# A token tower on one core: the closing of the second batch and the end of the first, reordered among the products of the last stage

**Trace summary.** The page is one execution under the profiler, slowest core; times in us unless marked ns, Lnnn a source line. Parts: engine busy times, 40 slices in busy tenths (PEclk is TensorE's granted clock), DMA queues, the critical chain, the costliest instruction groups (busy, mean ns, idle before and its releaser), DMA issues. The chain is left out here.

```text
span 639.2 us, 6219 instructions
## 1 busy us (share of the span) xinstructions
PE 457.6 (72%) x1814; PEld 173.0 (27%) x1814; DVE 566.3 (89%) x520; ACT 327.5 (51%) x446; POOL 449.9 (70%) x215
## 2 busy tenths in 40 slices
PE   4588857866675777666767767666698538879975
PEld 2355212222221222122222212122253213233422
DVE  5668878999999999999998999999998999698592
ACT  1477785665476467557544953766645321321201
POOL 5533649969768976986797699669767527447752
PEclk9799898897879788899867989996888656989978
DMA  7605839857857995696599569657857575083000
GB/s 121 76 1 144 188 104 248 204 145 190 206 133 195 191 206 145 186 207 163 150 201 206 148 182 200 171 136 194 204 131 198 148 171 126 1 196 85 1 17 17
DMA packets 30869, 94.84 MB, mean 148 GB/s; under 512 B 6016, under 2 KB 8064, under 8 KB 30720
## 3 DMA queue, kind: packets, MB, share of 16 engines
q1 hardware_dynamic: 30336, 94.05, 60.5%
q0 software_dynamic: 512, 0.53, 2.2%
HBM read 80.93 MB, written 5.24 MB: 135 GB/s over the span
## 5 line engine op out<-in xcount | busy, mean ns | idle before, releaser
L635 POOL TENSOR_TENSOR arena<-arena 128x1024 f32<-128x1024 f32 x128 | 302.4, 2369 | 97.1 <-DVE arena L1295 95.3
L1295 DVE TENSOR_TENSOR_SCAN arena<-arena,u 128x1024 f32<-128x1024 f32 x128 | 292.5, 2285 | 16.1 <-ACT arena L940 6.0
L940 ACT ACTIVATE arena<-arena,a_cur 128x1024 f32<-128x1024 f32 x126 | 143.9, 1148 | 125.8 <-DMA arena<-dl_hbm 125.0
L1663 PE MATMUL u<-stack,sel 128*128 128x512 f32 x248 | 109.4, 526 | 121.0 <-DVE arena L1295 118.7
L1281 DVE TENSOR_TENSOR u<-u,arena 128x1024 f32<-128x1024 f32 x128 | 154.7, 1209 | 5.1 <-PE u L1663 3.0
L1663 PEld LDWEIGHTS u<-stack,sel 128*128 128x128 f32 x248 | 44.3, 216 | 226.7 <-DVE arena L1295 205.0
L1638 PE MATMUL y<-arena,cst 128*32 128x512 f32 x512 | 83.6, 732 | 5.8 <-POOL arena L635 5.8
L1834 PE MATMUL u<-arena 128*64 128x512 f32 x256 | 62.7, 634 | 3.5 <-DVE arena L1411 3.5
L663 POOL TENSOR_TENSOR arena<-arena 128x1024 f32<-128x1024 f32 x12 | 28.4, 2375 | 21.0 <-PE u L1834 20.9
L663 POOL TENSOR_TENSOR arena<-arena,hn 128x1024 f32<-128x1024 f32 x12 | 28.6, 2395 | 12.1 <-PE u L1834 9.1
L1457 PE MATMUL p_bank<-arena 64*128 64x512 f32 x56 | 31.0, 677 | 5.2 <-ACT arena L717 5.2
(11 more groups left out here) (376 smaller groups left out, 638.2 us busy)
## 6 DMA issues: line engine op xcount, KB each, us to landing
arena<-dl_hbm SPq DMA_DIRECT2D x126, 512.0 KB, 4.6
arena<-x_hbm SPq DMA_DIRECT2D x16, 512.0 KB, 11.2
dl_hbm<-arena SPq DMA_DIRECT2D x8, 512.0 KB, 4.2
stack<-hi SPq DMA_DIRECT2D x16, 256.0 KB, 6.4
stack<-lo SPq DMA_DIRECT2D x16, 256.0 KB, 7.1
wraw<-in_wpack SPq DMA_DIRECT2D x4, 385.5 KB
arena<-in_lattice SPq DMA_DIRECT2D x1, 1024.0 KB, 8.3
arena<-in_spack SPq DMA_DIRECT2D x1, 768.0 KB, 8.2
```

Source lines behind the costliest of these rows:

```text
L635: nc.gpsimd.tensor_tensor(hst[t % H_RING], hst[t % H_RING], crep[unit[1]], ALU.mult).then_inc(hc_done, 1)
L940: nc.scalar.activation(dta[t % A_RING], dta[t % A_RING], ACT.Exp, scale=a_cur[:, g:g + 1]).then_inc(dta_ready, 1)
L1295: nc.vector.tensor_tensor_scan(hst[s % H_RING], dta[s % A_RING], u_pair[s % 2][:, :], 0.0, ALU.mult, ALU.add).then_inc(scan_done, 1)
L1663: last = nc.tensor.matmul(u_pair[t % 2][:, half * H:(half + 1) * H], sel[:, SEL + g * P:SEL + (g + 1) * P], stack[b][:, o:o + H], start=Tr ...
```

**Timings so far.**

| what | value |
|---|---|
| time, median of 3 runs | 636.68 us (636.37 to 637.27) |
| the profiled execution: its time, its span | 640.99 us, 639.2 us |
| TensorE matmul busy, share of the span | 457.6 us, 72% |
| VectorE busy | 566.3 us, 89% |
| ScalarE busy | 327.5 us, 51% |
| GpSimd busy | 449.9 us, 70% |
| granted TensorE clock, mean of the span | 0.868 of full speed |
| `use_product` matmuls (L1834), batch 0 and 1 | 256, 62.7 us busy |
| products on VectorE (L1411) | 20 + 20, 47.1 us busy |
| products on GpSimd (L663) | 12 + 12, 57.0 us busy |

**Reference program.**

```python
h = tok(x, embedding, gates)
h = h + attn(layernorm(h), ...)      # closing: d = layernorm(cat(xf, xb) @ down_w.T + down_b) * x2
                                     #          d @ w3.T + b3 + x
h = h + ffn(layernorm(h), ...)

def ffn(x, gate_w, lattice_weights, out_w, out_b, ln_g, ln_b):
    logits = einsum('bsd,ed->bse', x, gate_w)
    top_logits, indices = top_k(logits, 6)
    scores = softmax(top_logits)
    xW = einsum('bsd,bskde->bske', x, lattice_weights[indices])
    lattice_out = einsum('bske,bsk->bse', xW, scores)
    h = x + einsum('bsd,ed->bse', lattice_out, out_w) + out_b
    mu, var = mean(h), mean(square(h - mu))
    return (h - mu) * rsqrt(var + eps) * ln_g + ln_b
```

**Modification.** Four things are done, all in the last stage.

- The end of batch 0 on VectorE: its last part, `end(0, 5)` (scale by the root, add the residual, release the store), stood before product 50 and now stands behind the last product and ahead of `end(1, 4)`. ScalarE copies the scores 6 ahead of `end(0, 4)` and no longer behind it.
- The gates of batch 1: `close(1, 11)` (top 8, subtraction, match and replace) and `close(1, 12)` (mask, softmax sum, division) stood together before product 16; the second now stands before product 19. The transpose, its split in high and low parts and the token scale move from products 16, 20, 22 and 28 to 20, 24, 25 and 30. ScalarE copies the scores 3 ahead of `close(1, 14)`.
- The sum of batch 1: TensorE runs the two matmuls with `fwd_blk` and `bwd_blk` and the spreading of the scores 1 ahead of the wait for the gated output; ScalarE copies these scores first.
- The addition of the scaled tokens to `h` is cut from `close(b, 17)` and becomes `close(b, 18)`, with a semaphore of its own: for batch 0 it moves from product 2 to product 46, and for batch 1 it stays behind its `close(1, 17)`.

```diff
@@ -408,6 +408,7 @@
         gate_made, top_done, gate_step, gate_exp = sem("gate_made"), sem("top_done"), sem("gate_step"), sem("gate_exp")
         gate_turned, gate_high, gate_low = sem("gate_turned"), sem("gate_high"), sem("gate_low")
         tok_made, tok_log, tok_rstd, tok_step = sem("tok_made"), sem("tok_log"), sem("tok_rstd"), sem("tok_step")
+        h_added = sem("h_added")
         rep_made, rep_kept = sem("rep_made"), sem("rep_kept")
         z_dve, z_pool, z_used = sem("z_dve"), sem("z_pool"), sem("z_used")
         lat_kept, proj_made, end_square, end_step = sem("lat_kept"), sem("proj_made"), sem("end_square"), sem("end_step")
@@ -422,9 +423,10 @@
         pool_z = [m for m in range(NZ) if WHO[m % ND] == "P"]
 
 
-        CLOSE_DVE = {6: (YZ,), 9: (2,), 11: (5,), 15: (9,), 16: (11, 12), 20: (14,), 28: (17,)}
-        CLOSE_PE = {1: (YZ,), 3: (1,), 4: (3,), 7: (7,), 10: (10,), 16: (13,), 22: (15,)}
-        END_DVE, END_PE = {48: (4,), 50: (5,)}, {40: (0,), 42: (2,)}
+        CLOSE_DVE = {6: (YZ,), 9: (2,), 11: (5,), 15: (9,), 16: (11,), 19: (12,), 24: (14,), 30: (17, 18)}
+        CLOSE_PE = {1: (YZ,), 3: (1,), 4: (3,), 7: (7,), 10: (10,), 20: (13,), 25: (15,)}
+        H_ADD = {46: 0}
+        END_DVE, END_PE = {48: (4,)}, {40: (0,), 42: (2,)}
 
         def spread_no(m):
             return m // ND
@@ -1033,22 +1035,22 @@
 
             run_slots(act.Fori, slot, prepare, normalise, second, close, settle)
 
+            keep_scores(1)
             close(1, 2)
-            keep_scores(1)
             close(1, 4)
             close(1, 6)
             close(1, 8)
             keep_scores(2)
             close(1, 11)
+            keep_scores(3)
             close(1, 14)
-            keep_scores(3)
             close(1, 16)
             keep_scores(4)
             end(0, 1)
             keep_scores(5)
             end(0, 3)
+            keep_scores(6)
             end(0, 4)
-            keep_scores(6)
             keep_scores(7)
             end(1, 1)
             end(1, 3)
@@ -1363,15 +1365,17 @@
                         nc.vector.tensor_tensor(tiles(two_halves(c_rest[b])[half]), tiles(src[:, 0:TC * D]),
                                                 stat_of(b, 2)[:, half * TC:(half + 1) * TC].unsqueeze(2)
                                                 .to_broadcast([P, TC, D]), ALU.mult).then_inc(tok_step, 1)
+                if k == 18:
                     dve.wait_ge(h_whole, 2)
-                    dve.wait_ge(tok_step, 3 * b + 2)
-                    nc.vector.tensor_tensor(h[:, mine], h[:, mine], c_rest[b], ALU.add).then_inc(tok_step, 1)
+                    dve.wait_ge(tok_step, 2 * b + 2)
+                    nc.vector.tensor_tensor(h[:, mine], h[:, mine], c_rest[b], ALU.add).then_inc(h_added, 1)
 
             def end(b, k):
 
                 mine = slice(b * J * D, (b + 1) * J * D)
                 e0 = 6 * b
                 if k == 4:
+                    dve.wait_ge(h_added, 2 - b)
                     for half, src in enumerate(end_bank[b]):
                         dve.wait_ge(end_square, 2 * b + half + 1)
                         nc.vector.tensor_tensor(tiles(two_halves(c_rest[b])[half]), tiles(src[:, 0:TC * D]),
@@ -1387,8 +1391,6 @@
                         nc.vector.tensor_tensor(tiles(scaled), tiles(scaled),
                                                 stat_of(b, 2)[:, half * TC:(half + 1) * TC].unsqueeze(2)
                                                 .to_broadcast([P, TC, D]), ALU.mult).then_inc(end_step, 1)
-                        if half == 0:
-                            dve.wait_ge(tok_step, 3 * b + 3)
                         dve.wait_ge(end_step, e0 + half + 5)
                         nc.vector.tensor_tensor(two_halves(c_gw[b])[half], scaled, two_halves(h[:, mine])[half], ALU.add) \
                             .then_inc(out_ready, 1)
@@ -1403,12 +1405,15 @@
                         slot(None, (BLOCKS - 1, 1), None, 3)
                     else:
                         close(1, k)
+                if m in H_ADD:
+                    close(H_ADD[m], 18)
                 for k in END_DVE.get(m, ()):
                     end(0, k)
                 if m in dve_z:
                     x, scores, _ = factors(m)
                     wait_factors(dve, m)
                     nc.vector.tensor_tensor(zring[m % ZRING], x, scores[:, :], ALU.mult).then_inc(z_dve, 1)
+            end(0, 5)
             end(1, 4)
             end(1, 5)
 
@@ -1739,13 +1744,15 @@
                     if b == 0:
                         pe.wait_ge(skip_kept, NB)
                     else:
-                        pe.wait_ge(tok_step, 3)
+                        pe.wait_ge(tok_step, 2)
                     pe.wait_ge(turned_back, b + 1)
                     pe.wait_ge(kept_w, 3)
-                    pe.wait_ge(yz_done, 2 * BLOCKS - 1 + b)
                     pe.wait_ge(set_step, SET_BLK)
                     nc.tensor.matmul(p_bank[:, :], fwd_blk[:, :], xs[:, x_at(0, b):x_at(0, b) + H], start=True, stop=False)
                     nc.tensor.matmul(p_bank[:, :], bwd_blk[:, :], x_turned[:, b * H:(b + 1) * H], start=False, stop=False)
+                    pe.wait_ge(yz_done, 2 * BLOCKS - 1 + b)
+                    if b:
+                        spread_scores(1)
                     for half in range(2):
                         last = nc.tensor.matmul(p_bank[half * D:(half + 1) * D, :], last_w[:, :],
                                                 yz[:, half * H:(half + 1) * H], start=False, stop=True,
@@ -1786,7 +1793,7 @@
             def end(b, k):
                 if k == 0:
                     if b == 0:
-                        pe.wait_ge(tok_step, 6)
+                        pe.wait_ge(tok_step, 4)
                     else:
                         pe.wait_ge(z_dve, made_before(dve_z, NZB + 3 * ND))
                         pe.wait_ge(rep_kept, 14)
@@ -1845,8 +1852,6 @@
                         sum_states((BLOCKS - 1, 1), 3, 1)
                     else:
                         close(1, k)
-                        if k == 1:
-                            spread_scores(1)
                 for k in END_PE.get(m, ()):
                     end(0, k)
                 if m % ND == 2 and m > ND:
```

**Estimate beforehand.** The last stage was taken to run mostly through TensorE, whose waits could be won: 636.7 - 6.2 - 1.6 - 0.8 = 628.1 us, taken as 628.6 us for batch 0's moved addition, range 625.5 to 632.0 us.

**After the run.** Faster: a run takes 0.91% less time than it did.

| | kernel before | changed kernel |
|---|---|---|
| median | 636.59 us (635.46 to 637.47, 6 runs) | 632.61 us (630.75 to 633.66, 6 runs) |
| ratio | | 0.9909, 95% interval 0.9880 to 0.9939 |
| profiled execution: its time, its span | 640.99 us, 639.2 us | 632.88 us, 631.1 us |
| granted TensorE clock, mean | 0.868 | 0.871 |

The kernel is faster. The medians differ by 4.0 us; the ratio, which is not the quotient of the two medians, stands for 5.8 us of 636.6 us, with an interval of 3.9 to 7.6 us. The two profiled spans differ by 8.1 us, but not all of that is the change: the last scan, up to which nothing was touched, ends at 534.58 us before and at 533.02 us after. What follows it took 104.62 us before and takes 98.08 us after, 6.54 us less.

What follows compares the result with a forecast made beforehand.

Steps and rivals of the forecast that it cites:

- the end of batch 0: Last stage: moving batch 0's last VectorE part away should remove TensorE's idle time and slow matmuls, 6.2 us.
- The pause: TensorE idle before product 51: 3.54 us of waiting plus 2.65 us of slow matmuls behind it, both removed.
- The moved part: Batch 0's last VectorE part falls into 9.15 us of VectorE idle time before batch 1's end, costing nothing.
- the gates: Batch 1, split in two: four more products for TensorE, transpose 3.5 us later; half the 3.2 us wait won, 1.6 us.
- the sum: Batch 1: two early matmuls fill TensorE's idle 1.68 us, VectorE loses a 2.30 us addition; counted 0.8 us.
- the late addition: Batch 0's addition now stands among products TensorE needs, so 628.6 us was taken instead of 628.1 us.

**Why the kernel got faster, and by less than forecast.**

The kernel was forecast at 628.6 us, 8.1 us under 636.7 us; it took 632.61 us, against 636.59 us for the kernel before in the same set of runs, with a ratio of 0.9909 (0.9880 to 0.9939), which is 5.8 us. The direction and the main cause were right, the size was too large, and the median lies 0.6 us above the stated range of 625.5 to 632.0 us; by the ratio, 0.9909 of 636.7 us, it is 630.9 us and inside.

**The main cause is the end of batch 0.** Its last part held VectorE among the products of batch 1. One addition of 128 by 256 took 2.45 us there, and TensorE, whose ring of six products had run dry, stood idle for 3.54 us. The forecast named that one addition; the scaling right behind it was as slow, and the two together took 5.0 us:

```profile
610.85 2.56 DVE L1387 TENSOR_TENSOR hi<-hi,small 128x256 f32<-128x256 f32 x1
613.45 0.42 DVE L1393 TENSOR_TENSOR lo<-hi,h 128x256 f32<-128x256 f32 x1
```

With that part behind the last product, and nothing else changed but the place of one pair of score copies, the kernel took 633.26 us against 638.81 us, a ratio of 0.9910 (0.9875 to 0.9945): the whole measured gain. With only that part put back into the changed kernel it took 638.27 us against the same 638.81 us, a ratio of 0.9976 (0.9950 to 1.0001), and the pause returned, 3.54 us long.

**The pause cost more than its own length, as forecast.** The forecast counted 3.54 us of waiting and 2.65 us of slow matmuls behind it, 6.2 us. From the spread of the last scores to the finished sum it took 21.58 us before and 15.20 us after, 6.38 us less. TensorE's granted clock shows why: it was 0.50 of full speed (1.2 GHz) in the 4 us behind the pause, where 10 matmuls started, and 1.00 (2.4 GHz) all through the same products in the changed kernel. The window of the kernel before (from:to us, length, busy us of PE, PEld, DVE, ACT and POOL, granted clock, DMA share, GB/s):

```profile
615.00:619.00 4.00, 3.94 (x10) 1.19 (x12) 4.00 (x5) 0.00 (x0) 0.10 (x1) 0.50 0.04 13
```

With the last part put back, keeping TensorE busy with four matmuls of no use during the pause, and changing nothing else, kept the clock at 1.00 and took 2.3 us off that stretch (19.24 against 21.53 us), so the slow matmuls came from the idling. The Trainium skill says, in "TensorE: Matmul & The Clock Gate", section "What's actually happening", that the throttled clock is the default state and that activity releases it. By that rule the traces agree: the clock fell in the pause and stayed up when the pause was filled.

**The moved part is free where it now stands, as forecast.** Its first addition takes 2.46 us there as well, but VectorE had 9.15 us of idle time before the end of batch 1, and 5.33 us are left. The same kind of addition takes 0.42 us when GpSimd is idle, as the row at 613.45 us above shows. SBUF is the core's on-chip memory for tiles, PSUM the one that TensorE's sums go to. The Trainium skill ("GPSIMD Engine Reference", section "Specifications") has GpSimd's interfaces to the SBUF shared with VectorE, with contention for VectorE's instructions with two SBUF inputs. The traces agree: this addition has two SBUF inputs and grows from 0.42 to 2.45 us beside a GpSimd product, while VectorE's products, one of whose inputs is in PSUM, keep their 1.2 us. No run moved GpSimd's products away, so this cause is read from the traces and not tried.

**The step that failed is the gates.** The forecast said that three products of VectorE would come between the two parts of the gates, leave TensorE four products to work on, and so win half of a wait of 3.2 us, 1.6 us. That was a misreading of the order: the second part stands before product 19, so VectorE makes only products 16 and 17 between the parts, and TensorE, done with product 18, waits for product 19, which is made behind the second part. The wait was 3.3 us before and 3.61 us after, and the transposes behind it started 14.2 us after the first top 8 instead of 9.2 us, 5.0 us later where the forecast had 3.5 us. From the first top 8 to the spread of the last scores it took 49.65 us before and 50.38 us after, and with the gates joined again the changed kernel had the same ratio as with them split (0.9903 and 0.9909, each to about 2 us either way). With the second part one product later, behind product 19, the wait fell to 1.65 us and that stretch to 47.09 us, and the kernel took 630.61 us against 639.82 us, a ratio of 0.9863 (0.9832 to 0.9894). So a gain of that kind was there, one place further on; its size is less sure, as the intervals overlap and 1.1 us of the 3.3 us in the one trace come from a multiplication of VectorE in the second part, 1.09 us long there and 2.21 us in the changed kernel.

**The sum of batch 1 was sized too small.** The forecast gave 0.8 us to the two matmuls and the score spread that run ahead of the gated output. From the start of the gated output to the first top 8 it took 18.05 us in the three traces with the old order and 15.98 to 16.17 us in the five with the new one, 1.9 to 2.1 us less. The forecast counted on TensorE's idle 1.68 us and on the addition of 2.30 us that VectorE no longer makes ahead of the gated output. The second brought nothing that shows: with it the gated output started 7.49 and 8.11 us after the scan's end, without it 8.11 us in the changed kernel. What the forecast left out is VectorE behind the sum, which had waited 3.83 us for the scores of product 8 ahead of its first step on the new sum, and now waits 1.69 us. In the one pair of traces before and after, 0.6 us of this was lost ahead of it, where the gated output started 8.11 us after the scan's end instead of 7.49 us: the 16 matmuls it waits for took 3.64 us there and 2.25 us before. The second trace of the kernel before also has 8.11 and 3.64 us, so that is no cost of the change.

**The late additions cost next to nothing.** That of batch 1 grew from 0.69 to 2.49 us, as it now falls beside a GpSimd product, and the eight products around it took 7.91 us instead of 7.68 us. That of batch 0, moved among the products where VectorE had waited 2.47 us for TensorE, took 2.39 us and left that stretch at 10.96 us.

**The tail is 0.37 us longer, and why stays open.** From the copy of the last sum to the end it takes 7.85 us before and 8.22 us after. VectorE's first scaling of batch 1 started right after the first of two roots before, and now starts after the second (0.71 us of waiting, 0.34 us before). All five traces with the late additions of the changed kernel have it (8.15 to 8.24 us), the three without them do not (7.80 to 7.85 us), the one with the end move alone among these. The end move is thus not its cause; what in the rest of the change is, was not tried.

The forecast's terms against the pair of traces: 6.2 us against 6.38 us for the end, 0.8 us against 1.26 us for the sum, 1.6 us against a loss of 0.73 us for the gates, nothing against a loss of 0.37 us for the tail; 8.1 us against 6.54 us in all, with 0.5 us that the forecast took off for the late addition. The measured 3.9 to 7.6 us hold that. That 6.54 us come as near to the 8.1 us as they do is in part luck: what the sum brought beyond its 0.8 us makes up for a part of what the gates did not bring.

**What to carry to other kernels.**

Work that no one waits for yet should not stand among instructions that feed the busiest engine: look for idle time of the same engine further on, and price a pause of TensorE with the slow matmuls behind it, here 2.3 us on 3.5 us. When a long step is split so that work can run in between, write out which item each engine takes next on both sides of the cut: here the cut lay one product too early, and it was worth nothing there and, in the one trace, 3.3 us one place later. A wait that TensorE shows may be only the shorter half of what an earlier result brings; follow the result through the other engines' waits too.

**What the runs showed of the hardware beside that.**

- TensorE's clock is found in different states at the same place. Eight matmuls behind the joined gates took 2.21, 2.63, 3.68 and 3.68 us in four traces; two of these, 2.21 and 2.63 us, are of the same kernel. A slow stretch ahead of a wait costs nothing (24 matmuls in 7.07 us, then a wait of 0.54 us), one behind it costs in full, so the stretch around the gates scatters by 3.3 us.
- The untouched part ahead of the last stage scatters more than the whole change is worth: the last scan ended between 530.51 and 537.56 us in the eight traces. Differences of whole spans say little here; differences from the end of the last scan on do.
